# Attention block on eight cores: first quarters of the next x prepared at steps 8 and 9, a value job ahead of the first scores, and bf16 warm-up products on zeros

**Profile.** The page is one execution under the profiler, slowest core; times in us unless marked ns, Lnnn a source line. Parts: engine busy times, 40 slices in busy tenths (PEclk is TensorE's granted clock), DMA queues, the critical chain, the costliest instruction groups (busy, mean ns, idle before and its releaser), DMA issues.

```text
span 218.3 us, 3362 instructions; the slowest of 8 cores (216.3 to 218.3 us)
## 1 busy us (share of the span) xinstructions
PE 204.7 (94%) x1226; PEld 107.1 (49%) x1226; DVE 167.6 (77%) x227; ACT 165.7 (76%) x184; POOL 55.7 (25%) x30
## 2 busy tenths in 40 slices
PE   0789899999999989999999999999999999999993
PEld 0766676555333435555655445554555243335431
DVE  1795654799697968993999489997998499389753
ACT  2166786999899967996788879996778699875720
POOL 8518625010800034005300170008000800250000
PEclk9999999999999999999999999999999999999999
DMA  5873650333400031333000043330020200000022
GB/s 126 199 257 147 242 192 3 146 144 111 182 0 0 3 120 55 139 131 139 0 5 0 0 148 146 144 144 3 0 99 2 96 3 0 0 0 3 0 96 96
DMA packets 10036, 18.12 MB, mean 83 GB/s; under 512 B 1312, under 2 KB 1824, under 8 KB 10016
## 3 DMA queue, kind: packets, MB, share of 16 engines
q1 hardware_dynamic: 9584, 17.33, 22.8%
q10 hardware_dynamic: 432, 0.53, 0.7%
HBM read 3.18 MB, written 2.10 MB: 24 GB/s over the span
## 4 chain that ended last, share of the span: by engine, by line
PE 77%; ACT 8%; DVE 6%; issue 5%; DMA 3%; POOL 0%; DVEq 0%; ACTq 0%; POOLq 0%
PE st L1077 25%; PE po L1090 22%; PE pj L884 9%; PE pj L1016 7%; ACT probs L578 7%; PE pj L982 5%; DMA xs<-x 3%; PE st L904 2%; DVE acc_v L811 2%; PE po L1016 1%; PE po L982 1%; PE pj L1150 1%; DVE bn L609 1%; DVE xs L735 1%; PE st L1098 1%
## 5 line engine op out<-in xcount | busy, mean ns | idle before, releaser
L578 ACT ACTIVATE probs<-st,neg_bound 128x1024 f32<-128x1024 f32 x124 | 131.8, 1117 | 27.3 <-PE st L1077 25.9
L811 DVE TENSOR_TENSOR acc_v<-acc_v,probs 128x2048 f32<-128x2048 f32 x34 | 77.8, 2288 | 2.6 <-ACT probs L578 1.1
L1077 PE MATMUL st<-qs,ks 128*128 128x512 f32 x244 | 75.3, 421 | 0.8 <-ACT probs L578 0.5
L468 POOL TENSOR_TENSOR acc_g<-probs 128x1024 f32<-128x1024 f32 x16 | 37.8, 2385 | 120.9 <-ACT probs L578 100.7
L1090 PE MATMUL po<-probs,v 128*32 128x512 f32 x512 | 63.4, 600 | 0.0
L1077 PEld LDWEIGHTS st<-qs,ks 128*128 128x128 f32 x244 | 40.3, 188 | 40.4 <-ACT probs L578 30.0
L1090 PEld LDWEIGHTS po<-probs,v 128*32 128x32 f32 x512 | 12.5, 108 | 29.0 <-issue 27.5
L811 DVE TENSOR_TENSOR acc_v<-acc_g,probs 128x2048 f32<-128x2048 f32 x8 | 18.3, 2284 | 3.1 <-POOL acc_g L468 3.1
L712 DVE STREAM_TRANSPOSE scratch<-pj 128x512 f32<-128x512 f32 x7 | 5.0, 714 | 13.5 <-PE pj L982 13.5
L748 DVE SCALAR_TENSOR_TENSOR part_l<-pj,vec,part_h 128x512 fp32r<-128x512 f32 x12 | 9.0, 748 | 7.1 <-ACT part_h L487 7.1
L1098 PE MATMUL st<-group_mean 128*128 128x128 f32 x18 | 5.2, 453 | 7.1 <-DMA xs<-x 6.3
(11 more groups left out here) (149 smaller groups left out, 206.5 us busy)
## 6 DMA issues: line engine op xcount, KB each, us to landing
qs<-part_h SPq DMA_DIRECT2D x16, 256.0 KB, 2.5
ks<-part_h SPq DMA_DIRECT2D x12, 256.0 KB, 2.4
qs<-part_l SPq DMA_DIRECT2D x8, 256.0 KB, 2.5
ks<-part_l SPq DMA_DIRECT2D x6, 256.0 KB, 2.5
out<-xs SPq DMA_DIRECT2D x3, 512.0 KB, 2.8
xs<-x SPq DMA_DIRECT2D x1, 1024.0 KB, 7.0
ks<-oh SPq DMA_DIRECT2D x4, 256.0 KB, 3.1
xs<-x SPq DMA_DIRECT2D x2, 256.0 KB, 5.9
```

Source lines behind the costliest of these rows:

```text
L468: nc.gpsimd.tensor_tensor(acc_g[:, hs, :], probs[:, (T - 1) % RING, hs, :], probs[:, T % RING, hs, :], ALU.add).then_inc(added_g, 1)
L578: nc.scalar.activation(probs[:, T % RING, 2 * h:2 * h + 2, :], score_pairs[pair_of_scores(2 * T + h)], ACT.Exp, bias=neg_bound[:, g:g + 1] ...
L811: nc.vector.tensor_tensor(acc_v[:, :, :], before[:, :, :], probs[:, T % RING, :, :], ALU.add).then_inc(added_v, 1)
L1077: ins = nc.tensor.matmul(score_pairs[pair_of_scores(k)][:, j, :], ks[:, g, 2 * e + j, P * m:P * m + P], qs[:, g, 2 * e + j, HALF * h:HALF ...
```

**Old kernel.**

- time, median of 3 runs: 220.63 us (219.92 to 220.7)
- profiled execution: 220.1 us, span of its slowest core 218.3 us
- TensorE busy: 204.7 us, 94% of the span
- VectorE busy: 167.6 us, 77%
- ScalarE busy: 165.7 us, 76%
- GpSimd busy: 55.7 us, 25%
- chain that ended last: TensorE 77%, ScalarE 8%, VectorE 6%, issue 5%, DMA 3%
- TensorE busy, by 40 slices in tenths: `0789999999999989999999999999999999999993`
- granted clock of TensorE, by 40 slices in tenths: `9999999999999999999999999999999999999999`

**Computes.**

```python
# x: 16 images of 256 channels x 1024 positions, 8 heads of 32 channels
xn = _group_norm(x, gn_scale, gn_bias).reshape(B, Cc, N)      # 8 groups, eps 1e-5
q = jnp.einsum('oc,bcn->bon', wq, xn) + bq[None, :, None]     # k and v likewise
...
attn = jnp.einsum('bhcn,bhcm->bhnm', q, k) * (1.0 / jnp.sqrt(jnp.float32(d)))
attn = jax.nn.softmax(attn, axis=-1)
out = jnp.einsum('bhnm,bhcm->bhcn', attn, v).reshape(B, Cc, N)
out = jnp.einsum('oc,bcn->bon', wo, out) + bo[None, :, None]
return x + out.reshape(B, Cc, H, W)
```

**Change tried.** Two of the four quarters of the next x are rounded at steps 8 and 9 instead of 11 and 13, and the first is split at step 9 instead of 16. The rounding of a quarter waits for the last projection that reads its half of `xh`, no longer for the last of all. In the prologue the value job of tiles 2 and 3 is filled ahead of the first scores instead of behind them. The warm-up products, whose result nothing reads, become bf16 products of 256 columns on zeros in place of fp32 ones of 128 columns. There were 4 behind the first quarter of x and 5 behind the statistics; now there are 8, 4 and 3 behind the first three quarters as they arrive, 4 behind the mean, 8 behind the variance and 2 behind the reciprocal deviation.

```diff
-STATS_STEPS, AGGREGATE_STEP, RSTD_STEP, GAINS_STEP, X_STEPS = (1, 1, 2, 2), 3, 5, 6, (11, 13, 15, 16)
-
-X_SPLIT_STEPS = (16, 16, 17, 17)
+STATS_STEPS, AGGREGATE_STEP, RSTD_STEP, GAINS_STEP, X_STEPS = (1, 1, 2, 2), 3, 5, 6, (8, 9, 15, 16)
+
+X_SPLIT_STEPS = (9, 16, 17, 17)
...
-                            if s // MB == X_SPLIT_STEPS[0] // MB and not bd.last:
+                            if s // MB == X_SPLIT_STEPS[-1] // MB and not bd.last:
...
                 if b > 0:
-                    act.wait_ge(job_filled, BODIES[b - 1].number(("q", 1, 1, 0)))
+                    act.wait_ge(job_filled, BODIES[b - 1].number([("k", 0, 1, 0), ("q", 1, 1, 0)][h]))
...
+            nc.vector.memset(squares[:, 0, 0:HALF // 2], 0.0).then_inc(zeros_set, 1)
             nc.vector.memset(ones[:, :], 1.0).then_inc(constants, 1)
...
                 for i in range(products):
-                    nc.tensor.matmul(st[0][:, 0, 0:P], group_mean[:, :], group_mean[:, :], start=True, stop=True)
-
+                    nc.tensor.matmul(st[0][:, 0, 0:HALF // 2], squares[:, 0, 0:P], squares[:, 0, 0:HALF // 2],
+                                     start=True, stop=True)
+
+            pe.wait_ge(zeros_set, 1)
+            pe.wait_ge(x_first[0][0], 16)
+            warm_up(8)
+            pe.wait_ge(x_first[0][1], 16)
+            warm_up(4)
+            pe.wait_ge(x_first[1][0], 16)
+            warm_up(3)
             pe.wait_ge(constants, 1 + P // D)
-            pe.wait_ge(x_first[0][0], 16)
-            warm_up(4)
...
-                elif job == ("v", 1, 1):
+                elif job == ("v", 2, 1):
                     products_of_first_step()
...
                 if job == ("mean",):
-                    warm_up(1)
+                    warm_up(4)
                 elif job == ("var",):
+                    warm_up(8)
+                    pe.wait_ge(rstd_ready, 1)
                     warm_up(2)
-                    pe.wait_ge(rstd_ready, 1)
-                    warm_up(1)
-                    pe.wait_ge(offset_ready, 1)
-                    warm_up(1)
```

More of the change, by code:

```diff
@@ L317, in attention_block @@
         wo_rounded, wo_split = sem("wo_rounded"), sem("wo_split")
+        zeros_set = sem("zeros_set")
         constants, rows_set, gps_constants = sem("constants"), sem("rows_set"), sem("gps_constants")
```

**Effect.** Change in run time: -0.48%.

| | before | after |
|---|---|---|
| median | 220.39 us | 219.45 us |
| ratio after to before, 95% interval | | 0.9952 (0.9939 to 0.9965) |
| profiled execution | 220.1 us | 219.75 us |
| spans of its eight cores | 216.3 to 218.3 us | 214.2 to 218.0 us |

The kernel is 0.48% faster, about 1.05 us. The forecast was 218.9 us, within 217.6 to 220.5.

The account below looks back on a forecast made before the run. TensorE was taken to bound the steps (94% busy), leaving gains only in the prologue and its idle times. 220.6 less 0.9 (warm-ups), 0.5 (value job) and 0.3 (next x) gave 218.9 us, 217.6 to 220.5 eight times in ten.

Parts of the forecast that it names:

- a gain of over 0.5%: Whole kernel: faster by over 0.5% was given chance 0.68, within 0.5% 0.21, slower by over 0.5% 0.11.
- the old warm-ups left the first projections at the slow pace, and bf16 ones could bring the fast pace: Prologue: first projections start 0.43 us apart, later ones 0.23; longer unbroken bf16 work from 6.35 us should bring the fast pace.
- the fast pace would be there in time and hold on all cores: Prologue: fast pace before the first projection; ten to twelve products save up to 2.4 us, about 1.9 us let through.
- its way to the other side: Pace late or lapsing before the reciprocal deviation, mean's delay alone, late sums stalling step 10: 221.8 us; over 0.5% slower 0.11.
- the mean comes 1.0 us later: Prologue: the mean queues behind fifteen slow warm-ups and lands near 10.1 us instead of 9.17; 1.0 us lost.
- The warm-up term of 0.9 us: Prologue: about 1.9 us saved in the first projections, less 1.0 us for the later mean; net gain 0.9 us.
- the 1.9 us forecast: First projections: of up to 2.4 us saved, x quarters and ScalarE's drains let through about 1.9 us.
- The value job, 0.5 us: Prologue: twelve products (1.4 us) fill 0.96 us idle; first exponentials some 0.5 us later, second scores 1.4 sooner; gain 0.5 us.
- The next x, 0.3 us: Step 17's wait of 0.68 us eased by earlier quarters, while roundings at steps 8 and 9 delay exponentials and sums; gain 0.3 us.

**Why the prediction was right in its direction and too large in its size.**

The forecast was 218.9 us, a gain of 1.7 us on 220.6; measured were 219.45 against 220.39, ratio 0.9952, about 1.05 us. That a gain of over 0.5% was the likeliest outcome just missed: it was 0.48%. The main cause of the gain is in the prologue, and it takes two parts of the change together: the bf16 warm-ups, which let TensorE start the first projections at its fast pace on part of the cores, and the value job set ahead of the first scores, where TensorE had stood idle. On one chip the value job alone gave 0.9984, the warm-ups alone 1.0004, both 0.9945 (0.9926 to 0.9964), as much as the whole change. Taken out of the whole change, the warm-ups left a ratio of 1.0001 (0.9971 to 1.003) and the value job one of 1.0002 (0.9983 to 1.002). The third part, the earlier quarters of the next x, gave nothing: with their steps put back and the rest of the change kept the ratio was 0.9936 (0.991 to 0.9962).

- **That the old warm-ups left the first projections at the slow pace, and bf16 ones could bring the fast pace: right.** Before, products of 512 columns started 0.43 us apart until they were nearly done, in the slowest core, and at that pace at first in all 24 cores profiled with the old warm-ups. In the kernel after, eight warm-ups of 256 columns ran in 1.03 us, the fast pace, before the first projection was due.
- **That the fast pace would be there in time and hold on all cores: the step that failed.** The prediction named a pace that comes too late, or a lapse while TensorE waits for the reciprocal deviation, only as its way to the other side, and both happened on part of the cores. In 31 of 56 cores profiled with these warm-ups (8 behind the variance and 2 behind the reciprocal deviation) the twelve products of the first projections took 3.0 us, in the other 25 between 4.3 and 5.2, against 4.65 on the average before. On 14 of these 25 the pace had been fast and lapsed before the projections, 12 of them behind the variance's warm-ups; on 11 it had not yet been fast. In the profiled execution of the kernel after, cores 4 and 6 had x at 6.73 and 6.32 us: core 6 kept the pace and ended at 216.8 us, core 4 did not (granted clock 0.57 of full, so 1.2 of 2.4 GHz for 86% of 14 to 18 us) and ended at 218.0, as the slowest. The time is that of the slowest of eight cores: the warm-ups alone cut the mean span by 0.68 us and left that of the slowest core where it was (0.10 us more, within the noise), and in their profile the three slowest cores (218.8, 218.9 and 219.1 us) were just the three without the fast pace. With 12 and 8 products in the two waits in place of 8 and 2, all eight profiled cores had the fast pace for the projections (3.04 to 3.21 us), a lowered mean clock showed on 1 of 48 cores instead of 32 of 184, and the slowest core's mean span was 217.18 us, against 217.95 for the kernel with 8 and 2 and the next x's steps as before, on the same chip. The longer warm-ups both bridge the waits and give a late core more time, and no run separates the two. By the Trainium skill, TensorE: Matmul & The Clock Gate, section "What's actually happening", the number of products at the slow pace differs from run to run of the same kernel. The traces agree: over the eight cores of the kernel before, the same twelve products took 3.96 to 5.26 us.
- **That the mean comes 1.0 us later: 0.8, and most of it came back.** It was taken up 3.61 us after x arrived instead of 2.82. At the fast pace the mean and variance products and the shorter warm-ups behind them were quicker, and GpSimd's step for the reciprocal deviation took 0.71 us instead of 1.00 in this execution, so the first projection started 7.36 us after x instead of 7.08, 0.3 us later. (These are of the slowest core; on the average of eight it was 0.2 us, and 0.5 with the warm-ups alone.)
- **The warm-up term of 0.9 us was mis-sized:** in the slowest core it was -0.10 us alone. Together with the value job it was 0.82 (218.34 less 217.52). With the warm-ups alone the projections themselves were 0.96 us shorter on the average of eight profiled cores, half of the 1.9 us forecast, as three of the eight did not have the pace; 0.47 us of that went into their later start and 0.36 into the stretch from the product of the score bound to that of the bias job, in which the first and second scores lie and for which the prediction had no warm-up term. (These are from one profiled execution of each kernel.)
- **The value job, 0.5 us: right in size alone, as far as the noise tells, and needed beside the warm-ups.** Alone it shortened the time from the bound's product to the bias job's from 6.4 to 5.7 us, and the slowest core's mean span by 0.43 us (ratio 0.9984, 0.9959 to 1.0009). The first scores came 0.6 us later behind the bound's product, as forecast; the second came 0.9 us sooner, not 1.4. What I did not see is that it also sets right what the warm-ups disturb: with the warm-ups and the old order this stretch was 6.8 us on the average and up to 7.65, mostly because the second scores started 4.06 us behind the first instead of 3.82. With the value job ahead of the first scores it is 5.8. What delays the second scores with the warm-ups and the old order stays open, and so does most of the 0.9 us that the two parts give beyond their sum in the slowest core.
- **The next x, 0.3 us: nothing.** The wait of 0.68 us at step 17 did go. But the split of the first quarter at step 9 began 0.12 us after a sum of GpSimd and took 2.82 us instead of 0.69, the roundings at steps 8 and 9 put ScalarE's part of q back by 1.0 us (with the split at step 12 VectorE took up its part of q 27.2 us behind the bias job instead of 26.2), and TensorE waited 0.84 and 0.79 us in steps 10 and 11. From the bias job to the sums of section 2 it was 50.2 us before and 50.2 or 50.3 after, in every core. With the split at step 12 the remainder took 0.69 us and the stretch was still 50.2, as VectorE is nearly full there (98% busy for 6 us, then 95%). With the second rounding back at step 13 and GpSimd's sums behind the split it was 49.8. So the idle time of VectorE at step 9 was real (1.67 us), but GpSimd's work and the roundings filled it. The Trainium skill, SBUF — State Buffer, section "Who interferes with whom", states that a VectorE instruction with two inputs in SBUF contends with a GpSimd instruction that reads SBUF, and that the ports they share are locked for one of them, by the order of issue. The trace agrees: the subtraction has two such inputs, began 0.12 us behind the first of GpSimd's two sums, and ended at 57.67 us, 0.5 us after that sum had ended (54.73 and 2.39).

**What to carry to other kernels.**

Read a warm-up by whether the fast pace is still there at the first product that counts, on every core; a kernel timed by its slowest core need not get anything from a pace that only some hold, and more warm-ups in the waits ahead of the work are what nearly ended the lapses here. Before moving VectorE work with two SBUF inputs into an idle time, look at what GpSimd does in it. And where two changes sit on one chain, measure the four corners: alone, one of these gave 0.4 us and the other nothing, and together they gave 1.2.

**What the runs showed of the hardware that was not expected.**

- The granted clock was 1.00 in the prologue of the kernel before, while products of 512 columns started 0.43 us apart, 1.2 columns per ns. In the kernel after it fell to 0.57 when the pace fell back after having been fast, and rose to 1.00 again in 18 to 22 us. So the record did not show the slow pace from which a core started, only later falls; the distance between the starts of equal products showed both.
- fp32 warm-ups of 128 columns kept TensorE busy 2.05 us from the arrival of x and most of the time behind, and yet none of the 24 cores profiled with them had the fast pace at the start of the first projections. With the bf16 ones it was there by 11.18 us in the slowest core. The two sets differ in type, columns and number, and in the waits between them, so which of these counts is open. Nor is the sample complete: on one chip 22 of 216 cores of the kernel before had a mean clock below 0.995 over 27 executions, and no trace was kept of them.
- x reaches the cores at different times: TensorE's first warm-up of the kernel after started between 4.11 and 6.73 us. From the bias job on the profiled cores need nearly the same, 188.2 us on the average after and 188.1 before, so that the spread of 3.8 us between the spans was made ahead of it: by x's arrival and by the prologue. To the end of TensorE's last product it is even closer, 184.7 to 184.8 us on all eight cores after.
